# An AdaLN block with attention and a mixture of experts: five expert units whose rows are complete early, per-batch statistics, and a later modulation

## The chip, the cores and the metric

The kernel runs on one core of a Trainium2 chip. The metric is device microseconds of that core for one execution, as a median of several runs. TensorE (PE) does the matrix products, VectorE (DVE), ScalarE (ACT) and GpSimd (POOL) the work on tiles, SyncE (SP) issues most of the transfers. Every engine runs its own instructions in the order in which they were written and waits for the others on semaphores.

## What is computed

Four batches of 1024 rows of 128 numbers go through one transformer block:

```python
mod = (silu(c) @ wmod).reshape(4, 6, 1, -1)          # sa, ca, ga, sb, cb, gb
ga, gb = sign(ga)*max(|ga|, .25), sign(gb)*max(|gb|, .25)
h = layernorm(x) * (1 + ca) + sa
x = x + ga * attention(h)                            # 16 heads of width 8, full softmax
h = layernorm(x) * (1 + cb) + sb
x = x + gb * ffn(h)                                  # 8 experts, 128 -> 512 -> 128, exact gelu
# ffn: gates = (h @ gate_w + gate_b) / temperature; top 2 experts, softmax of their two gates
```

All of it is in float32 accuracy: the attention scores from three bfloat16 parts, the experts' products from a high and a low part (three passes of the PE for each product).

## The kernel before

**Sizes.** A batch is `KG = 2` groups of `G = 512` rows, so there are `NG = 8` groups (g). A (batch, head) pair is one step of attention, `HEADS = 64` steps (n). The 8192 (row, chosen expert) entries are sorted by expert in DRAM (`rows_dram`, a region of `REGION` rows for each expert) and worked on in `UNITS = 23` units (u) of `BLK = 512` rows of one expert, the most that 8192 entries in 8 experts can need.

**Start.** SP loads the inputs. DVE takes the row statistics of all 32 tiles (`row_stats`, L970, two loops), joins them (`row_moments`), POOL takes the inverse root (`rstd_of`, L540), then DVE normalises groups 0 and 1, works out the gates `ga` (`gates`, L952 to L963) and enters a loop over the other groups: `normalise_rows` (L991), and `split_qv` (L1012 to L1025), which moves v out of PSUM and splits q in three parts. PE makes the modulation of the first layer norm and of `ga` (L1400, L1402), transposes the attention weights, makes the three modulations of the second part (L1413), and then transposes the rows (L1423) and makes q, k and v (L1429 to L1434). One semaphore, `w_loaded`, counts all 13 small loads, and PE waits for all of them ahead of the weights' transposes.

**Attention.** In each step PE makes the scores twice (once for the row maxima two heads ahead, L1465, once for the exponentials, L1476) and the products with v (L1490). DVE reduces the maxima (L1044), ACT takes the exponentials (L862). Small extra work is put at numbered places of a step by the dictionaries `score_extra` and `max_extra`: the shift, the outputs, and, from step 16 on, for the batch that is finished (r), its turn, projection, second layer norm, router and ranks, so that POOL sends the rows of batches 0 to 2 to `rows_dram` during attention (L694). ACT writes the transposed maxima once in each step (L804).

**Between attention and the experts.** The last batch has its turn after the last step: output, `turn_out` (L1521), `project_out` (L1531), statistics, `rows_made_here` on DVE (L1264, L1270), `turn_rows` (L1543), `router` (L1553), top 2 on DVE (L1095 to L1147), `ranks` (L1562, L1563), positions (L1187). Then DVE works out from the totals where each expert's rows end (`ends_at`, L1305) and which block each of the 23 units takes (`unit_at`, L1309 to L1319). SP clears 512 rows behind each expert's end (`clear_rows`, L414, eight transfers), while POOL sends the last batch's rows in 16 indirect transfers (L694). When all have landed, SP loads the first unit's rows (`load_x`, L470). `load_w1` (L475) and `load_w2` (L481) load a unit's weights; each load first reads a row number or an expert number out of SBUF into SP's registers.

**Units.** PE's order is `x_columns(0)`, `up(0)`, `x_columns(1)`, and then for each u: `up(u+1)`, `x_columns(u+2)`, `y_back(u-1)`, `down(u)` (L1616, L1627, L1649, L1639). ACT makes the high part of the rows (`x_parts`, L882), the gelus (L891, L893) and the output with its bias (L901); DVE the low parts (`x_lows`, L1337 to L1340; `low_parts`, L1329, L1331) and the weighted rows (`scale_rows`, L1349), which POOL scatters to `y_dram` (L739, four transfers for each unit). Rows and weights have two buffers each, and so have the outputs (`y_rows`). At the end SP reads `y_dram` back, DVE adds the two entries of each row, and the result is stored.

## Time and profile before

| | us |
|---|---|
| median of 3 runs | 999.76 |
| lowest and highest run | 998.41, 1000.4 |
| the profiled execution, its own time | 998.36 |
| its span in the trace | 996.5 |
| PE, DVE, ACT, POOL busy | 870.6, 815.9, 738.5, 379.8 |

The trace is of one execution; 1.86 us of its time lie outside its span. A line of the timeline has the start, the length, the engine and line, the operation with out<-in, the shape, the number of instructions merged, and in brackets the idle time before it with what ended it. Lengths of merged instructions cover all of them. An "L" number is a line of the kernel before unless the text says otherwise.

### The profile page before, as it was taken

To read this page: it belongs to the slowest core of one execution; us is meant where nothing else is said; L and a number is where in the kernel's file an instruction comes from. 1 tells how busy PE (TensorE), PEld (TensorE's weight loads), DVE (VectorE), ACT (ScalarE), POOL (GpSimd) and SP (SyncE) were. 2 spreads that over 40 slices of the span, in tenths; PEclk is the share of its full clock that TensorE was granted. 3 is DMA by queue.
4 is the path that set the end of the run, shared out by engine and by line. 5 is a ranking of instruction groups with operands and counts; after the bars stand their busy time and mean duration, and the time that the engine had idled before them with its cause. 6 is when DMAs were issued, how large, how long until landed. Compare 5 with 4: busy or idle time off the path is not lost.

```text
span 996.5 us, 20818 instructions
## 1 busy us (share of the span) xinstructions
PE 870.6 (87%) x7443; PEld 363.1 (36%) x7443; DVE 815.9 (82%) x1167; ACT 738.5 (74%) x1423; POOL 379.8 (38%) x743
## 2 busy tenths in 40 slices
PE   4769999999999999999999999999994059999960
PEld 3431222222332322232332223232223048888850
DVE  6889999999899899999989999989924237777745
ACT  1653999999889889989988998987991047777740
POOL 4451342211317035342513433522341505666670
PEclk9775999999999999999999999999996569999985
DMA  3252112002101101300110220120020537777726
GB/s 117 99 179 58 27 33 85 26 18 69 43 18 63 40 20 54 100 19 18 64 45 27 67 71 20 28 81 2 12 76 1 181 93 227 230 239 244 236 71 253
DMA packets 48308, 83.58 MB, mean 84 GB/s; under 512 B 11604, under 2 KB 22671, under 8 KB 48208
## 3 DMA queue, kind: packets, MB, share of 16 engines
q1 hardware_dynamic: 43216, 73.80, 23.6%
q0 software_dynamic: 4992, 8.48, 2.5%
q8 instruction: 59, 0.97, 0.4%
q14 instruction: 41, 0.34, 0.1%
HBM read 54.19 MB, written 29.48 MB: 84 GB/s over the span
## 4 chain that ended last, share of the span: by engine, by line
PE 56%; ACT 18%; DVE 15%; issue 5%; POOL 3%; DMA 2%; DVEq 1%; SPq 0%; POOLq 0%; ACTq 0%
ACT probs L862 17%; PE psum L1490 17%; PE psum L1476 16%; DVE nmax L1044 8%; PE psum L1627 7%; PE psum L1639 6%; PE psum L1509 2%; POOL rows_dram L694 1%; PE psum L1465 1%; PE psum L1616 1%; POOL y_dram L739 1%; PE psum L1553 1%; PE psum L1531 1%; PE psum L1649 1%; ACT pv_sb L809 1%
## 5 line engine op out<-in xcount | busy, mean ns | idle before, releaser
L1044 DVE TENSOR_REDUCE nmax<-psum 128x1 f32<-128x1024 f32 x512 | 596.6, 1216 | 40.7 <-PE psum L1465 39.7
L862 ACT ACTIVATE probs<-psum 128x512 f32<-128x512 f32 x1024 | 559.2, 594 | 63.3 <-PE psum L1476 56.3
L1465 PE MATMUL psum<-k_stack,q_stack 48*128 48x512 bf16 x1024 | 334.9, 392 | 9.7 <-DVE nmax L1044 6.4
L1476 PE MATMUL psum<-q_stack,k_stack 51*128 51x512 bf16 x1024 | 332.7, 386 | 10.0 <-ACT probs L862 3.7
L1490 PE MATMUL psum<-probs,v_stage 128*32 128x256 f32 x4096 | 328.7, 393 | 0.7
L570 POOL CAST nmax_p<-nmax 128x8 bf16<-128x8 f32 x64 | 12.1, 190 | 399.3 <-DVE nmax L1044 399.3
L1476 PEld LDWEIGHTS psum<-q_stack,k_stack 51*128 51x128 bf16 x1024 | 71.7, 93 | 231.0 <-ACT probs L862 177.6
L1490 PEld LDWEIGHTS psum<-probs,v_stage 128*32 128x32 f32 x4096 | 81.7, 108 | 195.1 <-ACT probs L862 153.4
L739 POOL DMA_INDIRECT y_dram<-y_rows,unit_to x92 | 98.5, 1071 | 74.8 <-DVE y_rows L1349 52.7
L1331 DVE TENSOR_TENSOR hid_hl<-hid,hid_hl 128x512 fp32r<-128x512 f32 x92 | 63.7, 693 | 40.7 <-ACT hid_hl L893 39.1
L1465 PEld LDWEIGHTS psum<-k_stack,q_stack 48*128 48x128 bf16 x1024 | 68.3, 93 | 31.6 <-DVE nmax L1044 24.1
L694 POOL DMA_INDIRECT rows_dram<-row_buf,pos x64 | 62.5, 976 | 38.5 <-issue 21.1
L1627 PE MATMUL psum<-xuT,w1u 128*128 128x512 f32 x276 | 71.9, 412 | 3.8 <-issue 2.3
L1639 PE MATMUL psum<-hid_hl,w2u 128*128 128x512 f32 x276 | 70.2, 403 | 0.0
L891 ACT ACTIVATE hid<-psum,w1u 128x512 f32<-128x512 f32 x92 | 60.9, 689 | 5.0 <-PE psum L1627 4.6
L1627 PEld LDWEIGHTS psum<-xuT,w1u 128*128 128x128 f32 x276 | 54.2, 198 | 18.0 <-issue 4.4
L1639 PEld LDWEIGHTS psum<-hid_hl,w2u 128*128 128x128 f32 x276 | 50.3, 189 | 10.4
L901 ACT ACTIVATE yT<-psum,w2u 128x512 f32<-128x512 f32 x23 | 15.8, 689 | 36.2 <-PE psum L1639 36.2
L1616 PE MATMUL psum<-ident,xu 128*128 128x128 f32 x92 | 14.3, 279 | 27.2 <-DMA xu<-rows_dram 27.2
L1337 DVE TENSOR_TENSOR xuT<-psum,xuT 128x512 fp32r<-128x512 f32 x23 | 15.9, 691 | 26.9 <-ACT xuT L882 26.6
L882 ACT ACTIVATE xuT<-psum 128x512 fp32r<-128x512 f32 x23 | 13.7, 598 | 31.2 <-PE psum L1616 28.9
L893 ACT ACTIVATE hid_hl<-psum,w1u 128x512 fp32r<-128x512 f32 x46 | 31.7, 688 | 0.0
(192 smaller groups left out, 717.4 us busy)
## 6 DMA issues: line engine op xcount, KB each, us to landing
w1u<-w_dram SPq DMA_DIRECT2D x23, 514.0 KB, 4.6
w2u<-w_dram SPq DMA_DIRECT2D x23, 512.5 KB, 5.1
xu<-rows_dram SPq DMA_DIRECT2D x23, 260.0 KB, 2.7
w_dram<-w_parts SPq DMA_DIRECT2D x8, 514.0 KB
w_dram<-w_parts SPq DMA_DIRECT2D x8, 512.5 KB
w_raw<-in_L_ffn_W SPq DMA_DIRECT2D x16, 256.0 KB, 3.1
y_in<-y_dram SPq DMA_DIRECT2D x8, 512.0 KB, 7.0
q_dram<-q_parts SPq DMA_DIRECT2D x8, 384.0 KB, 2.9
```

Of the source, the lines that this page charges most:

```text
L694: nc.gpsimd.indirect_dma_start(rows_dram, bass.IndirectOffsetOnAxis(ap=pos[:, pair % 2, n, at:at + 1], axis=0), row_buf[:, r, n, t, :], No ...
L739: nc.gpsimd.indirect_dma_start(y_dram, bass.IndirectOffsetOnAxis(ap=unit_to[:, u, t:t + 1], axis=0), y_rows[:, q, t, :], None, bounds_chec ...
L862: nc.scalar.activation(probs[:, kt % RING, half * 512:(half + 1) * 512], score_bank("score", n, j), ACT.Exp, scale=SCALE).then_inc(score_r ...
L891: ins = nc.scalar.activation(hid[:, fc, :], bank(fc), ACT.Gelu, bias=bias)
L893: ins = nc.scalar.activation(hid_hl[:, q, 0, fc, :], bank(fc), ACT.Gelu, bias=bias)
L1044: nc.vector.tensor_reduce(nmax[:, m % SLOTS, qt:qt + 1], both, AX.X, ALU.max, negate=True).then_inc(max_read, 1)
L1331: nc.vector.tensor_tensor(low, hid[:, fc, :], high.bitcast(F32), ALU.subtract).then_inc(low_done, 1)
L1465: ins = mm(max_bank("max", m, qt, half=half), q_stack[rows_of(s, 0, ROWS), place(s), qt * P:(qt + 1) * P], k_stack[rows_of(s, 0, ROWS), pl ...
L1476: mm(score_bank("score", n, 2 * kt + half), k_stack[rows_of(s, 0, KROWS), place(s), kt * P:(kt + 1) * P], q_stack[rows_of(s, 0, KROWS), pl ...
L1490: last = mm(bank(PV)[32 * j:32 * j + 32, 0:PVW], v_stage[:, s, kt, :], probs[:, kt % RING, j * PVW:(j + 1) * PVW], start=kt == 0 and s % 2 ...
L1627: ins = mm(bank(fc), w1u[:, q, a * F + fc * P:a * F + (fc + 1) * P], xuT[:, q, b, :], start=j == 0, stop=j == 2)
L1639: ins = mm(bank(4), w2u[:, q, a * F + fc * P:a * F + (fc + 1) * P], hid_hl[:, q, b, fc, :], start=fc + j == 0, stop=fc == FC - 1 and j == 2)
```

## The change

It has three parts.

**Five full units.** Three batches give 6144 entries, so however they fall on the eight experts, at least `FULL = 5` blocks of 512 rows are filled when batch 2 has been sent. In step 60 PE sums the counts of the first three batches (`sums`, one product of 8 columns), ACT copies them, and DVE works out in six pieces (`full_blocks` to `full_placed`, seven instructions) which blocks are full (`full_at`). These are units 0 to 4; the other 18 are placed after the last batch as before, less the blocks taken. SP loads the first of them as soon as the first half of the last batch's rows is made and the rows of batches 0 to 2 have landed. PE, ACT and DVE run the start of unit 0 between the pieces of the last batch's router and ranks, and units 0 to 4 before they need what the last batch sends. `x_columns(5)`, `x_parts(5)` and `x_lows(5)` come behind `down(3)` instead of ahead of it. `y_rows` has four buffers instead of two.

**Statistics of batch 0 first.** DVE takes the statistics of 8 tiles, then their moments, then normalises groups 0 and 1; the 24 tiles of the other batches and their moments come after that, ahead of the loop. The attention weights have a semaphore of their own (`w_raw_loaded`). v leaves PSUM in one instruction instead of four.

**Second modulation in attention.** The twelve products L1413 and the three copies L762 move to steps 1 to 3 of attention, place 11. The gates `ga` are made by POOL in step 11 instead of by DVE in the start, and POOL's `wo_ga` and `gaboB` (L585, L586) in step 12; its work for the second part moves to steps 1, 7 and 10.

```diff
+    FULL = -(-((B - 1) * S * 2 - E * (BLK - 1)) // BLK)
+    YRING = 4
...
+        for n in range(3):
+            score_extra[n + 1, 11] = ("modulation", n)
...
+        score_extra[HEADS - 4, 2] = ("sums", 0)
...
# SP
             sp.wait_ge(w_stored, 32 * (E + 1))
-            sp.wait_ge(ends_ready, 1)
-            for e in range(E):
-                clear_rows(sp.value_load(ends_at[0:1, e:e + 1], min_val=0, max_val=E * REGION))
-            sp.wait_ge(units_ready, 1)
...
+            sp.wait_ge(full_ready, 1)
+            sp.wait_ge(last_rows_made, 1)
+            for r in range(ROW_RING):
+                sp.wait_ge(rows_sent[r], EARLY * KG // ROW_RING * 2 * GT * 16)
...
+            load_x(0)
             load_w1(0)
+            load_x(1)
             load_w2(0)
             load_w1(1)
+            load_w2(1)
+            load_x(2)
+            sp.wait_ge(ends_ready, 1)
+            for e in range(E):
+                clear_rows(sp.value_load(ends_at[0:1, e:e + 1], min_val=0, max_val=E * REGION))
+            load_x(3)
+            load_w1(2)
+            load_w2(2)
+            load_x(4)
+            load_w1(3)
+            load_w2(3)
+            load_w1(4)
+            sp.wait_ge(units_ready, 1)
             sp.wait_ge(rows_cleared, (E + 1) * 16)
             for r in range(ROW_RING):
                 sp.wait_ge(rows_sent[r], NG // ROW_RING * 2 * GT * 16)
...
+            load_x(FULL)
+            load_w2(4)
...
# PE
+            def late_modulation(n):
+
+                pe.wait_ge(score_read, score_at["modulation", n] + 1)
+                for b in range(B):
+                    last = mm(score_bank("modulation", n)[:, b * D:(b + 1) * D], silu_b[:, b, :],
+                              wmod[:, (3 + n) * D:(4 + n) * D], start=True, stop=True)
+                last.then_inc(score_ready, 1)
...
             for u in range(UNITS):
                 if u + 1 < UNITS:
                     up(u + 1, (u + 1) % 2)
-                if u + 2 < UNITS:
+                if u + 2 < UNITS and u + 2 != FULL:
                     x_columns(u + 2, u % 2)
+                if u == 1:
+                    pe.wait_ge(units_ready, 1)
                 if u:
                     y_back(u - 1, (u - 1) % 2)
                 down(u, u % 2)
+                if u + 2 == FULL:
+                    x_columns(u + 2, u % 2)
```

**DVE in the start.** Before, behind the moments of all tiles (`xn` are normalised rows, eight tiles for groups 0 and 1, then the loop):

```order
L984 TENSOR_SCALAR mean<-mean 128x32
L949 COPY mod_c<-psum 128x4
L950 TENSOR_SCALAR mod_c<-psum 128x4
L991 TENSOR_SCALAR xn<-x_sb,mean,rstd 128x128 x8
L955 RECIPROCAL rtemp<-tempB 128x1
L959 TENSOR_SCALAR gate_t<-psum 128x512
L960 TENSOR_SCALAR gate_t<-psum 128x512
L961 TENSOR_TENSOR gate_t<-psum,gate_t 128x512
L962 TENSOR_SCALAR gate_t<-gate_t 128x512
L963 SCALAR_TENSOR_TENSOR gaB<-gate_t 128x512
```

After, with its own line numbers:

```order
L1037 TENSOR_SCALAR mean<-mean 128x8
L1015 COPY mod_c<-psum 128x4
L1016 TENSOR_SCALAR mod_c<-psum 128x4
L1044 TENSOR_SCALAR xn<-x_sb,mean,rstd 128x128 x8
L1082 RECIPROCAL rtemp<-tempB 128x1
L1023 BN_STATS stats<-x_sb 128x6 x24
L1030 TENSOR_TENSOR mean<-stats 128x24
L1031 TENSOR_TENSOR var<-stats 128x24
L1032 TENSOR_TENSOR var<-stats 128x24
L1033 TENSOR_TENSOR var<-var 128x24
L1034 TENSOR_SCALAR var<-var 128x24
L1035 SCALAR_TENSOR_TENSOR var<-var 128x24
```

Between the first normalised rows and the loop now stand 24 statistics and their moments instead of the gates.

**PE between attention and the units.** Before, from the last `turn_rows` on (`hT` are the turned rows, `chosen` and `counts` the ranks' inputs):

```order
L1543 MATMUL psum<-ident,row_buf 128x128 x8
L1553 MATMUL psum<-gate_w,hT 128x8 x8
L1562 MATMUL psum<-chosen,before 128x64
L1563 MATMUL psum<-counts,ones_b 128x64
L1604 MATMUL psum<-counts,ones_b 128x8
L1616 MATMUL psum<-ident,xu 128x128 x4
L1627 MATMUL psum<-xuT,w1u 128x512 x12
```

After:

```order
L1636 MATMUL psum<-ident,row_buf 128x128 x8
L1716 MATMUL psum<-ident,xu 128x128 x4
L1646 MATMUL psum<-gate_w,hT 128x8 x8
L1727 MATMUL psum<-xuT,w1u 128x512 x12
L1655 MATMUL psum<-chosen,before 128x64
L1656 MATMUL psum<-counts,ones_b 128x64
L1757 MATMUL psum<-counts,ones_b 128x8
```

The first unit's transposes now stand ahead of the router, and its twelve products ahead of the ranks.

**DVE at the same place.** Before:

```order
L1187 CAST pos<-pos_f 128x16
L1305 TENSOR_TENSOR ends_at<-psum,e_first 128x8
L1309 TENSOR_TENSOR flags<-psum,block_at 128x64
L1312 SCALAR_TENSOR_TENSOR order<-ones_f,flags 128x64
L1313 SCALAR_TENSOR_TENSOR picked<-order,unit_no,flags 128x64
```

After:

```order
L1243 CAST pos<-pos_f 128x16
L1378 TENSOR_TENSOR hid_hl<-hid,hid_hl 128x512 x2
L1376 CAST hid_hl<-hid 128x512
L1378 TENSOR_TENSOR hid_hl<-hid,hid_hl 128x512
L1376 CAST hid_hl<-hid 128x512
L1378 TENSOR_TENSOR hid_hl<-hid,hid_hl 128x512
L1384 TENSOR_TENSOR xuT<-psum,xuT 128x512
L1386 COPY unit_w<-xu 128x4
L1387 COPY unit_to<-xu 128x4
L1436 TENSOR_TENSOR ends_at<-psum,e_first 128x8
```

The ends of the experts' rows are now worked out behind the low parts of unit 0 and of unit 1's rows.

**SP at the clears**, after the change; a `TENSOR_LOAD` reads a number for the transfer below it. The last load ahead of the clears and the first clear:

```order
L471 TENSOR_LOAD full_at
L471 ISA x2
L482 ISA
L482 DMA xu<-rows_dram 128x520
L511 TENSOR_LOAD ends_at
L511 ISA x2
L428 ISA
L428 DMA rows_dram<-no_rows 128x520
```

The last clear and the two loads behind it, the rows of unit 3 and `w1` of unit 2:

```order
L511 TENSOR_LOAD ends_at
L511 ISA x2
L428 ISA
L428 DMA rows_dram<-no_rows 128x520
L471 TENSOR_LOAD full_at
L471 ISA x2
L482 ISA
L482 DMA xu<-rows_dram 128x520
L475 TENSOR_LOAD full_at
L475 ISA x2
L487 ISA
L487 DMA w1u<-w_dram 128x1028
```

The eight clears stood ahead of every unit's load; now the loads of units 0 and 1 stand ahead of them, and those of units 2 to 4 behind.

## Rows read from the trace of the kernel before

**Rows 1.** Windows: PE, PEld, DVE, ACT, POOL busy; granted clock, DMA share, GB/s.

```profile
780.00:790.00 10.00, 0.00 (x0) 0.00 (x0) 0.81 (x4) 0.00 (x0) 7.81 (x8) 0.50 0.69 247
```

**Rows 2.** Timeline of PE from the last router to the sixth unit.

```profile
769.59 3.58 PE L1553 MATMUL psum<-gate_w,hT 128*128 128x8 f32 x16 [0.69 <-ACT hT L827]
777.47 0.23 PE L1562 MATMUL psum<-chosen,before 128*128 128x64 bf16 x1 [4.30 <-DVE counts L1147]
...
804.93 1.09 PE L1616 MATMUL psum<-ident,xu 128*128 128x128 f32 x4 [27.16 <-DMA xu<-rows_dram]
807.52 5.08 PE L1627 MATMUL psum<-xuT,w1u 128*128 128x512 f32 x12 [1.50 <-DVE xuT L1337]
...
815.38 4.59 PE L1627 MATMUL psum<-xuT,w1u 128*128 128x512 f32 x12 [2.34 <-issue]
...
842.47 2.96 PE L1627 MATMUL psum<-xuT,w1u 128*128 128x512 f32 x12
```

**Rows 3.** Timeline of SP: the eight clears.

```profile
780.40 8.71 SPq L414 DMA_DIRECT2D rows_dram<-no_rows  x8
```

**Rows 4.** DMA issues from 765 to 815 us: count, KB each, us to landing.

```profile
w1u<-w_dram SPq DMA_DIRECT2D x2, 514.0 KB, 5.0
xu<-rows_dram SPq DMA_DIRECT2D x3, 260.0 KB, 2.7
```

**Rows 5.** Timeline of POOL: first and last of 16 row sends; a send of outputs.

```profile
780.01 1.11 POOL L694 DMA_INDIRECT rows_dram<-row_buf,pos  x1 [17.05 <-DVE pos L1187]
...
799.09 0.96 POOL L694 DMA_INDIRECT rows_dram<-row_buf,pos  x1 [0.30 <-issue]
...
832.08 1.19 POOL L739 DMA_INDIRECT y_dram<-y_rows,unit_to  x1 [0.30 <-issue]
```

**Rows 6.** Timeline of DVE: the last batch's first group of rows, and the ends.

```profile
764.17 1.14 DVE L1270 SCALAR_TENSOR_TENSOR row_buf<-h_t,rstd,shB 128x128 f32<-128x128 f32 x4
...
779.14 0.16 DVE L1305 TENSOR_TENSOR ends_at<-psum,e_first 128x8 int32<-128x8 f32 x1
```

**Rows 7.** Timeline of ACT: the last ranks, gelu's table, the first gelu.

```profile
777.79 0.22 ACT L837 ACTIVATE rank_raw<-psum 128x64 f32<-128x64 f32 x1 [2.69 <-PE psum L1604]
...
806.67 1.28 ACT L891 ACT_TABLE_LOAD   x1
809.18 0.69 ACT L891 ACTIVATE hid<-psum,w1u 128x512 f32<-128x512 f32 x1 [1.22 <-PE psum L1627]
```

**Rows 8.** Timeline of DVE in the start: statistics and normalised rows.

```profile
8.83 1.96 DVE L970 BATCH_NORM_STATS2 stats<-x_sb  x8 [0.59 <-DMA x_sb<-in_L_attn_x]
...
15.88 2.06 DVE L970 BATCH_NORM_STATS2 stats<-x_sb  x8 [0.39 <-issue]
...
21.64 2.14 DVE L991 TENSOR_SCALAR xn<-x_sb,mean,rstd 128x128 f32<-128x128 f32 x8 [1.92 <-POOL rstd L540]
...
27.13 1.11 DVE L991 TENSOR_SCALAR xn<-x_sb,mean,rstd 128x128 f32 x4
```

**Rows 9.** Groups of POOL up to 75 us, shapes apart: busy, mean ns, idle.

```profile
L540 POOL TENSOR_TENSOR rstd<-vareps,mhalf 128x24 f32<-128x24 f32 x1 | 4.2, 4158 | 0.0
...
L540 POOL TENSOR_TENSOR rstd<-vareps,mhalf 128x8 f32<-128x8 f32 x1 | 1.7, 1676 | 0.1
```

**Rows 10.** Timeline of PE: second modulation, and a projection inside attention.

```profile
15.36 5.20 PE L1413 MATMUL psum<-wmod,silu_b 128*128 128x128 f32 x24
...
267.72 1.16 PE L1531 MATMUL psum<-wo_ga,kf 128*128 128x128 f32 x8
```

**Rows 11.** Timeline of ACT: one line in each step of attention.

```profile
239.24 0.25 ACT L804 ACTIVATE nmaxT<-psum 24x128 bf16<-24x128 bf16 x1
248.78 0.26 ACT L804 ACTIVATE nmaxT<-psum 24x128 bf16<-24x128 bf16 x1
259.33 0.25 ACT L804 ACTIVATE nmaxT<-psum 24x128 bf16<-24x128 bf16 x1
270.27 0.25 ACT L804 ACTIVATE nmaxT<-psum 24x128 bf16<-24x128 bf16 x1
```

356 lines of the change are left out of this document (208 added, 148 removed).

## The prediction

> **What bounds the kernel now.** The reader should look at three stretches, each for what ends its last wait. First the chain between attention and the experts: PE's router starts at 769.59 us, its ranks at 777.47, and the next thing that PE does is the transpose of the first unit's rows at 804.93, after 27.16 us of waiting for the load of these rows [rows 2]. In these 27 us POOL sends 16 times, from 780.01 to 799.09, a send every 1.27 us [rows 5], and PE does nothing while the DMA engines move 247 GB/s at a share of 0.69 [rows 1]. Behind it PE has the expert units without a gap: `up(1)` starts at 815.38 and `up(5)` at 842.47, and from there one unit follows another. Four units take 27.1 us there, 1.6 of it because the first group of products is slow (4.59 instead of 2.96): 6.4 to 6.5 for one, and that is what PE needs. So whatever brings `up(5)` forward brings the end forward by as much, since POOL's last sends and the reading back follow PE's last units as before. Second the start: DVE normalises its first rows at 21.64 and enters its loop at 27.13 [rows 8]. Third attention, where a step is 9.5 us and extra work makes it longer [rows 11].
>
> **Term 1, the first five units.** I follow the order of the change with the lengths of before; times are those of the old trace, as if nothing ahead had moved.
>
> SP may load as soon as the first group of the last batch's rows is made, 764.17 + 1.14 = 765.3 [rows 6]. From the end of `ends_at` (779.30) to the first clear SP took 1.1 us [rows 3, 6], and the eight clears, each with a number read out of SBUF, take 8.71 us, 1.19 from one to the next [rows 3]. The loads are of the same kind, so the rows of unit 0 are issued at 766.4 and land 2.7 later [rows 4], at 769.1; its `w1` is issued at 767.6 and lands at 772.6 (5.0, [rows 4]).
>
> PE: the transposes of unit 0 take 1.09 [rows 2] and stand ahead of the router, which so starts at 770.3 instead of 769.6 and ends at about 773.9. `up(0)` follows: 5.08 us, as it is at the low clock (0.50, 1.2 GHz [rows 1]) [rows 2], to 779.0. The counts are ready at 778.1, so the ranks come at 779.0, 1.5 us later than before. The price of the two edits is these 1.5 us for all that hangs on the ranks: POOL sends from 781.5 to 800.6, and its rows have landed for SP at about 803.7 (before: SP's wait was over 3 us after the last send began).
>
> ACT copies the ranks until 779.5 and then loads gelu's table, 1.28 us, which before stood under PE's first products [rows 7]; now it ends at 780.8 and gelu starts. Before, from the first gelu (809.18) to `up(1)` (815.38) it took 6.2 us [rows 2, 7], for that needs all gelus of unit 0, its low parts and the low part of unit 1's rows. So `up(1)` starts at 787.0, 28.4 us sooner than before.
>
> But this is not what is kept. `ends_at` now stands behind that low part in DVE's queue, so it is ready at about 787.5 instead of 779.3, and SP's eight clears run from 788.6 to 797.0. Behind them in SP's queue are the rows of unit 3 (798.2) and `w1` of unit 2 (799.4), which lands at 804.4. PE has finished `up(1)` and `down(0)` at about 794.7 (4.6 at the low clock, then 0.4 and 2.9; a group of twelve products at the high clock is 2.96 [rows 2]). It waits 9.7 us for `w1`: **the new wait on which the result depends most.** After it `up(2)` runs at the low clock again, so `up(3)` starts 6.5 + 1.8 later, at 812.7. `w2` of unit 3 waits for unit 1's output to leave PSUM (813.4) and `w1` of unit 4 is issued behind it at 815.7, lands at 820.7, and `up(4)` starts then, 1.5 us after PE could. `up(5)` comes 6.5 us later, plus 1.8 because its rows are transposed directly ahead of it instead of one group of products earlier (before, at the first unit, 2.6 us lie between the transposes' start and the products [rows 2]): 829.0. Before it was 842.47. **Term: −13.5 us.** The rows that `up(5)` needs were sent by 803.7 and are asked for at 816.9, so the sends themselves are hidden with 13 us to spare where SP issues, and 19 where PE needs them. Bounds: without the 9.7 us of waiting it is −23; with each group of products behind `up(2)` at the low clock, −4.
>
> **Term 2, the second modulation in attention.** In the start it costs PE 5.20 us [rows 10], but PE then waits for DVE anyway, so taking it away there gives nothing. In attention PE, DVE and ACT are all close to full. Eight of these records (one of three parts) are what a projection is, 1.16 us [rows 10], and ACT copies 0.6. A step without extra work takes 9.54 us (239.24 to 248.78); with the turn (four records and a copy) the next takes 10.55, and with turn and projection 10.94 [rows 11]: the extra work is paid for nearly whole. Three times 1.15: **+3.4 us**. Bounds: 1.8 (a third of it hidden each time) and 6 (the 5.20 of the start, and the copies). The gates on POOL cost nothing: POOL is idle for most of a step, and the work that used them first comes in step 17.
>
> **Term 3, the full blocks.** Seven small instructions of DVE in step 60. One such instruction is 0.16 [rows 6], most are twice as long: 1.1 to 2.2 us in a step where DVE has little room. **+0.8**, bounds 0 and 2.2.
>
> **Term 4, the start.** Eight statistics take 1.96 from 8.83 on, and from the end of the last statistics (17.94) to the first normalised rows (21.64) it was 3.7 us [rows 8]. So the first rows are normalised at 14.5 instead of 21.6. But the loop needs the other 24 tiles: 14.5 + 2.14 for the two groups, 24 statistics at 0.245 are 5.9, to 22.7 with the reciprocal; then moments and root, 3.7 again with POOL's root over 24 columns (4.16) instead of 8 (1.68) [rows 9]: the loop starts at 28.9, 1.8 later than now (27.13). The gates, whose place the statistics take, and POOL's roots of the other tiles had been under work that was there anyway. Given back: in the loop's first pass q, k and v of group 0 are long done, and v leaves in one instruction, some 0.2 less for each of eight groups, about 1.8 in all by estimate. **0 us**, bounds −7.1 (the lead of the first rows is kept) and +1.8.
>
> **Sum.** The profiled execution took 998.36 (span 996.5), 1.4 below the median of the runs, whose spread is 998.4 to 1000.4. 998.4 − 13.5 + 3.4 + 0.8 + 0 = **989 us**.
>
> **A rule against this change.** In the old trace the 16 row sends run while DVE is idle, 1.27 us apart; a send of outputs, beside a busy DVE, is 1.49 from the one behind it (1.19 + 0.30, [rows 5]), so 16 of them would take 3.5 us more, well inside the 13. The Trainium skill, page "SBUF — State Buffer", section "SBUF: two separate sides", states that while VectorE runs an instruction in a mode that uses both ports, GpSimd cannot write the descriptors of its own transfers, and gives 620 ns that became about 3100 beside a copy. The trace's 0.22 us more for a send has the sign of it, and a fifth of an instruction's length.
>
> **The rivals.**
> *No wait for `w1(2)`* (979 us). If SP gets through the clears much faster, or `ends_at` is ready early, PE goes on from 794.7. Against it: the order of SP's queue, and the 8.71 us. 989 − 9.7.
> *The start keeps its lead* (984 us). If POOL's root or the statistics hide better than I think, PE's and ACT's part of group 0 and 1 done early pulls the loop ahead by 5 us. Against it: the loop needs rows of group 2, whose root cannot be there before 28.5.
> *The low clock stays through the five units* (998 us). It is 0.50 at 780 to 790 [rows 1]. The groups `down(1)`, `up(3)`, `down(2)`, `up(4)`, `down(3)` would each take 5.08 instead of 2.96: 10.6, less the 1.5 that PE waits anyway. Before, the second group of products was already followed by fast ones; against it. The Trainium skill's page "TensorE: Matmul & The Clock Gate", section "HAM oscillation — how this bites in real kernels", tells of loops in which each wait for a transfer sends the array back to the low clock; here that would be the waits for `w1(2)` and `w1(4)`, and I have it once, in `up(2)`.
> *The sends become the bound, and the kernel slower* (1004 us). POOL's 16 sends stand beside DVE's work for units 0 to 3. PE needs their rows at about 827; that is met as long as a send comes every 2.47 us. From 3.2 us for each on, `up(5)` is so late (838) that the 4.2 us of terms 2 and 3 are not earned: the kernel is slower than before. If each waits for two groups of DVE like the 1.14 of [rows 6], it is 3.55: the last at 834.8, `up(5)` at 843.9, and 998.4 + 4.2 + 1.4 = 1004. What the Trainium skill's page "SBUF — State Buffer" states of a held port would lead here at its strongest. The 1.49 of [rows 5] speaks against it. In between (2.5 to 3.2 each) lies 994.
>
> **How the numbers follow.** The forecast 0.50 (by itself 985 to 993); no wait 0.13; the lead kept 0.12; low clock 0.08; sends a little late 0.05, and the bound 0.06; terms 2 and 3 at their upper ends (993) 0.06. The range that holds 8 in 10 goes from 977 to 997. A measurement of this kernel can tell 0.2%, 2 us, from no change. Faster by more than that (under 997.8 against the median): all but the last rival and most of the low clock's, 0.88; within it 0.05; slower 0.07.
>
> **What would show it.** In the trace after: the first rows normalised at about 14.5 but the loop at 28.9; three steps of attention longer by some 1.1; ranks at 1.5 later than before, counted from the router; a wait of PE of 8 to 11 us for `w1u` ahead of `up(2)`, right behind SP's clears; then no wait for rows; 16 sends 1.3 to 1.5 us apart. If PE goes into `up(2)` without that wait, or attention grows by over 6 us, or the start is shorter by over 3, the forecast is wrong in that term.

## The result and the profile after

The changed kernel took 986.08 us (median of 4, 984.25 to 989.37), the kernel before 1000.08 beside it (median of 4, 998.41 to 1000.95): a ratio of 0.9866, 95% interval 0.9836 to 0.9895. That is 1.3% less; the forecast was 989.0, with a range of 977 to 997. The profiled execution took 984.25, with a span of 982.4 against 996.5: 14.1 us less, and these are what the rest of the section divides.

| stretch, in the profiled executions | before | after | difference |
|---|---|---|---|
| start of the program to the first line of maxima on ACT (`nmaxT`) | 83.35 | 79.53 | −3.8 |
| from there to the 64th line of maxima, the last | 648.57 | 651.09 | +2.5 |
| from there to `up(5)` | 110.55 | 96.19 | −14.4 |
| from `up(5)` to the end of the span | 154.03 | 155.59 | +1.6 |

**The five units.** The timeline of PE of the kernel after, from the rows of unit 0 to `up(5)` (start, length, engine, line, operation; in brackets how long the engine had been idle and what ended that), answers to [rows 2]:

```profile
768.12 1.12 PE L1716 MATMUL psum<-ident,xu 128*128 128x128 f32 x4 [0.49 <-DMA xu<-rows_dram]
769.03 3.42 PE L1646 MATMUL psum<-gate_w,hT 128*128 128x8 f32 x16
772.30 5.16 PE L1727 MATMUL psum<-xuT,w1u 128*128 128x512 f32 x12
777.31 0.20 PE L1655 MATMUL psum<-chosen,before 128*128 128x64 bf16 x1
...
785.09 5.46 PE L1727 MATMUL psum<-xuT,w1u 128*128 128x512 f32 x12 [7.05 <-DVE xuT L1384]
...
802.01 5.49 PE L1727 MATMUL psum<-xuT,w1u 128*128 128x512 f32 x12 [8.12 <-DMA w1u<-w_dram]
...
811.16 2.89 PE L1727 MATMUL psum<-xuT,w1u 128*128 128x512 f32 x12
...
818.44 3.05 PE L1727 MATMUL psum<-xuT,w1u 128*128 128x512 f32 x12 [0.71 <-DMA w1u<-w_dram]
...
826.81 3.05 PE L1727 MATMUL psum<-xuT,w1u 128*128 128x512 f32 x12 [1.60 <-DMA w1u<-w_dram]
```

The wait of 27.16 us for the first rows is 0.49. `up(0)` stands between router and ranks, and `up(1)` runs at 785.09, where before it was 815.38. Then comes the new wait, 8.12 us for `w1` of unit 2, and behind it a group of twelve products at 5.49 instead of about 3. The next rows say where the wait comes from: DVE's sum `ends_at` (now behind the low parts of unit 0 and of unit 1's rows), and SP's timeline.

```profile
785.05 0.16 DVE L1436 TENSOR_TENSOR ends_at<-psum,e_first 128x8 int32<-128x8 f32 x1
```

```profile
785.98 8.79 SPq L428 DMA_DIRECT2D rows_dram<-no_rows  x8
795.67 0.36 SPq L482 DMA_DIRECT2D xu<-rows_dram  x1
796.80 0.35 SPq L487 DMA_DIRECT2D w1u<-w_dram  x1
...
815.29 0.34 SPq L482 DMA_DIRECT2D xu<-rows_dram  x1
```

The clears begin 0.8 us after `ends_at`, take 8.79 us ([rows 3] had 8.71, from 780.40), and `w1` of unit 2 leaves behind them and behind the rows of unit 3, 5.2 us before `up(2)`. The last of the rows above is the transfer for unit 5, the first that needs all sends. The sends on POOL, as in [rows 5]:

```profile
779.79 1.11 POOL L743 DMA_INDIRECT rows_dram<-row_buf,pos  x1 [18.10 <-DVE pos L1243]
...
783.75 1.48 POOL L743 DMA_INDIRECT rows_dram<-row_buf,pos  x1 [0.30 <-issue]
...
799.96 0.96 POOL L743 DMA_INDIRECT rows_dram<-row_buf,pos  x1 [0.30 <-issue]
```

Beside DVE's and ACT's work on the first units two of the sixteen sends took 1.48 us and the others about what they took before: from the first send to the start of the last it was 20.17 us, before 19.08.

**Attention.** A step is counted here by ACT's lines of maxima, as the time from one line to the next: step 1 goes from the first line to the second. The code's extra work of step n so falls into step n+2 of this count. Three steps carry a part of the second modulation. ACT's line of maxima at the two ends of the first of them, in the kernel after (to be read like [rows 11]):

```profile
98.83 0.25 ACT L859 ACTIVATE nmaxT<-psum 24x128 bf16<-24x128 bf16 x1
109.58 0.26 ACT L859 ACTIVATE nmaxT<-psum 24x128 bf16<-24x128 bf16 x1
```

Steps 3, 4 and 5 take 10.75, 11.12 and 10.74 us; in the kernel before 9.55, 9.93 and 9.54: +3.6. Steps 54 and 62 are 0.3 and 0.5 longer (10.21 and 10.47 instead of 9.93), which is +0.8. Two steps went the other way: step 58 had taken 13.44 and took 11.92, and step 2 took 0.25 less. Both differ between profiles of the same code as well, so these 1.8 us are not put down to the change; the last section comes back to them. All of the new work for the full blocks on DVE, the seven instructions, lies in step 62 (710.61 to 721.08). The first and the last of them:

```profile
710.99 0.22 DVE L1250 TENSOR_TENSOR full<-sums_so_far,block_end 128x64 f32<-128x64 f32 x1
...
718.38 0.15 DVE L1277 TENSOR_TENSOR full_at<-unit_f,block_none 128x2 int32<-128x2 f32 x1
```

**The start.** DVE of the kernel after, which answers to [rows 8]:

```profile
13.82 2.14 DVE L1044 TENSOR_SCALAR xn<-x_sb,mean,rstd 128x128 f32<-128x128 f32 x8 [1.87 <-POOL rstd L575]
...
15.95 4.72 DVE L1023 BATCH_NORM_STATS2 stats<-x_sb 128x6 f32<-128x128 f32 x24
...
27.23 1.43 DVE L1044 TENSOR_SCALAR xn<-x_sb,mean,rstd 128x128 f32 x4 [5.11 <-POOL rstd L575]
```

The first rows are normalised 7.8 us earlier, and the loop starts at 27.23 where it was 27.13. The 3.8 us lie inside the loop, before DVE's first maximum (70.20 before, 66.38 after). The copy of the values out of PSUM between the two, as a group of DVE, first of the kernel before (27 to 70.3 us), then of the kernel after (27.1 to 66.5): shapes and count, then busy us and mean ns, then idle us ahead of them.

```profile
L1012 DVE TENSOR_TENSOR v_all<-psum,bvB 128x128 f32 (+1 forms) x32 | 7.0, 280 | 5.4 <-PE psum L1434 5.4
```

```profile
L1062 DVE TENSOR_TENSOR v_all<-psum,bvB 128x512 f32 (+1 forms) x8 | 5.5, 684 | 3.7 <-PE psum L1528 3.7
```

The values leave PSUM in one instruction instead of four (−1.5 us), DVE waits less for them (−1.7), and its eight subtractions for `qf` took 7.3 instead of 8.4 (−1.1); the normalised rows took 0.5 more (10.8 and 11.3). That makes −3.8.

### The profile page after: what moved, and what is told of

Same layout as the page of the kernel before. It is cut to its first block, busy times and chain, and to the rows that moved or that the text cites. A ratio compares the mean times of both kernels' runs of the same rounds, so it can differ in the third digit from the quotient of the medians.

```text
span 982.4 us, 20726 instructions
## 1 busy us (share of the span) xinstructions
PE 872.7 (89%) x7444; PEld 364.1 (37%) x7444; DVE 810.9 (83%) x1150; ACT 739.4 (75%) x1425; POOL 389.7 (40%) x750
## 4 chain that ended last, share of the span: by engine, by line
PE 55%; ACT 17%; DVE 15%; issue 5%; DMA 4%; POOL 2%; SPq 1%; DVEq 0%; POOLq 0%; ACTq 0%
PE psum L1583 18%; PE psum L1569 17%; ACT probs L928 16%; DVE nmax L1100 9%; PE psum L1727 6%; PE psum L1739 4%; DMA w1u<-w_dram 2%; PE psum L1602 2%; PE psum L1558 1%; POOL y_dram L794 1%; DVE stats L1023 1%; PE psum L1646 1%; PE psum L1716 1%; PE psum L1624 1%; ACT pv_sb L864 1%
## 5 line engine op out<-in xcount | busy, mean ns | idle before, releaser
L1727 PE MATMUL psum<-xuT,w1u 128*128 128x512 f32 x276 | 75.5, 427 | 17.8 <-DMA w1u<-w_dram 10.7
L743 POOL DMA_INDIRECT rows_dram<-row_buf,pos x64 | 63.7, 996 | 39.5 <-issue 21.1
L1739 PE MATMUL psum<-hid_hl,w2u 128*128 128x512 f32 x276 | 70.3, 403 | 0.0
L859 ACT ACTIVATE nmaxT<-psum 24x128 bf16<-24x128 bf16 x64 | 16.3, 255 | 11.2 <-PE psum L1592 11.2
L1602 PE MATMUL psum<-ident,pv_sb 128*128 128x128 f32 x128 | 22.8, 300 | 0.5 <-ACT pv_sb L864 0.5
```

Of the source, the lines that this page charges most:

```text
L743: nc.gpsimd.indirect_dma_start(rows_dram, bass.IndirectOffsetOnAxis(ap=pos[:, pair % 2, n, at:at + 1], axis=0), row_buf[:, r, n, t, :], No ...
L1602: last = mm(o_ps[:, :, t, :], pv_sb[:, m % 2, t * P:(t + 1) * P], ident[:, :], start=True, stop=True)
L1727: ins = mm(bank(fc), w1u[:, q, a * F + fc * P:a * F + (fc + 1) * P], xuT[:, q, b, :], start=j == 0, stop=j == 2)
L1739: ins = mm(bank(4), w2u[:, q, a * F + fc * P:a * F + (fc + 1) * P], hid_hl[:, q, b, fc, :], start=fc + j == 0, stop=fc == FC - 1 and j == 2)
```

## Experiments

All are edits of the changed kernel unless the text says otherwise. Each was timed beside the kernel before on the same chip, so the ratios can be compared with one another and with 0.9866 of the change. The kernel before had medians of 998.93, 999.9 and 999.47 us in the three groups of runs.

The last table of this section gives the boundary of every profile, the stretch from ACT's last line of maxima to `up(5)`, a measure in which the drift of attention drops out. The times themselves carry that drift.

**1. The five units undone.** SP's early transfers, PE's `x_columns(0)` and `up(0)` and the parts of ACT and DVE go back behind the clears and the last sends; start and attention stay as changed. The edit, shortened:

```diff
 # SyncE
-load_x(0); load_w1(0); load_x(1); load_w2(0); load_w1(1); load_w2(1); load_x(2)
 sp.wait_ge(ends_ready, 1)
 ... (clears)
-load_x(3); load_w1(2); load_w2(2); load_x(4); load_w1(3); load_w2(3); load_w1(4)
+load_w1(0); load_w2(0); load_w1(1)   # all others behind the last send
 # TensorE
-x_columns(0, 0); router(B - 1); up(0, 0); ranks(B - 1)
+router(B - 1); ranks(B - 1); x_columns(0, 0); up(0, 0)
```

> The changed kernel with its first five units put back behind the last batch: SP clears, waits for all rows and then loads; PE, ACT and DVE take unit 0 behind ranks and units' numbers, as before the change. The full blocks are still worked out, the start and the modulation stay changed. If the early units are what the 14 us come from (in the two traces the first products of unit 5 come 14.4 us earlier counted from the last step of attention): 997 to 1000 us, with PE waiting 27 us for the first rows again. Rival, that the start and attention brought most of it: below 993 us.

Measured: 999.24 us (997.18 to 1002.96), ratio 1.0005, interval 0.9993 to 1.0017. PE's timeline shows the old wait again:

```profile
808.29 1.08 PE L1697 MATMUL psum<-ident,xu 128*128 128x128 f32 x4 [27.28 <-DMA xu<-rows_dram]
```

So the whole gain is that of the five units. Start and attention together are worth nothing: what the start gives (first maxima at 79.14 in this profile) attention takes. The four buffers of `y_rows` stay in this kernel; what they give to the early units was not tested by itself.

**2. `w1` of unit 2 ahead of the wait for `ends_at`.**

```diff
             load_x(2)
+            load_w1(2)
             sp.wait_ge(ends_ready, 1)
...
             load_x(3)
-            load_w1(2)
             load_w2(2)
```

> One line of the changed kernel moved: SP issues w1 of unit 2 ahead of the eight clears instead of behind them. If the 8.1 us that PE waits ahead of up(2) are the place in SP's queue, w1 is issued at about 784 and lands by 790, up(2) starts at about 794 right behind down(0), the wait for w1 of unit 3 is under 4 us and the end comes 7 to 8 us sooner: 977 to 979 us. Rival, that clears and row sends take the bandwidth so that w1 would land late wherever it is issued: up(2) at 800 or later and less than 2 us gained, 983 to 987 us.

Measured: 979.71 us (977.68 to 979.95), ratio 0.9801, interval 0.9784 to 0.9819: 6 us less than the change, and 0.7 above the upper end of what was expected. PE and SP of this kernel:

```profile
797.23 2.96 PE L1727 MATMUL psum<-xuT,w1u 128*128 128x512 f32 x12
802.82 0.66 PE L1716 MATMUL psum<-ident,xu 128*128 128x128 f32 x4 [2.64 <-DMA xu<-rows_dram]
...
803.67 4.59 PE L1739 MATMUL psum<-hid_hl,w2u 128*128 128x512 f32 x12
```

```profile
786.98 0.34 SPq L487 DMA_DIRECT2D w1u<-w_dram  x1
789.70 8.63 SPq L428 DMA_DIRECT2D rows_dram<-no_rows  x8
799.15 0.36 SPq L482 DMA_DIRECT2D xu<-rows_dram  x1
```

The wait for `w1(2)` is gone, and `up(2)` has its 2.96. But the rows of unit 3 are still behind the clears, PE waits 2.64 for them and the next group is slow (4.59): 6.4 us of boundary are won, where the wait and the slow `up(2)` together were 10.6.

**3. `ends_at` ahead of the low parts.** One instruction of DVE moves; SP's order stays.

```diff
+            dve.wait_ge(score_ready, score_at["totals",] + 1)
+            nc.vector.tensor_tensor(ends_at[:, :], ...).then_inc(ends_ready, 1)
             low_parts(0, 0, range(FC))
             x_lows(1, 1)
-            dve.wait_ge(score_ready, score_at["totals",] + 1)
-            nc.vector.tensor_tensor(ends_at[:, :], ...).then_inc(ends_ready, 1)
```

> One instruction of the changed kernel moved: DVE makes the ends of the experts' rows ahead of the low parts of unit 0, SP's order stays. If the place of that instruction in DVE's queue is what makes the clears late, they begin at about 780.2 instead of 786.0, w1 of unit 2 is issued at 791 and lands at 795.5 to 796, up(2) starts then: 6 us gained, 979 to 981 us. Rival (bandwidth, now shared by sends, clears and weights at once): w1 takes 7 us or more to land and the gain is under 3 us.

Measured: 974.13 us (972.82 to 975.24), ratio 0.9752, interval 0.9735 to 0.9769: 12 us less than the change, twice what was expected. SP's clears and the transfer behind them, and then PE:

```profile
778.85 8.70 SPq L428 DMA_DIRECT2D rows_dram<-no_rows  x8
...
789.51 0.35 SPq L487 DMA_DIRECT2D w1u<-w_dram  x1
...
796.66 0.34 SPq L487 DMA_DIRECT2D w1u<-w_dram  x1
```

```profile
794.44 3.04 PE L1727 MATMUL psum<-xuT,w1u 128*128 128x512 f32 x12 [1.54 <-DMA w1u<-w_dram]
...
802.19 3.06 PE L1727 MATMUL psum<-xuT,w1u 128*128 128x512 f32 x12 [1.00 <-DMA w1u<-w_dram]
...
817.42 3.00 PE L1727 MATMUL psum<-xuT,w1u 128*128 128x512 f32 x12 [1.99 <-DMA w1u<-w_dram]
```

The clears are 7.1 us earlier, of which 0.85 are the earlier end of attention, and with them everything behind. What had not been expected is the length of `up(2)`: after a wait of 1.54 us it takes 3.04, after the 8.12 of the changed kernel 5.49. The window from 800 to 810 us of the two kernels shows it as the clock (PE, PEld, DVE, ACT and POOL busy, the granted clock, share of DMA, GB/s), the changed kernel first:

```profile
800.00:810.00 10.00, 7.99 (x27) 6.46 (x28) 2.63 (x6) 4.29 (x7) 0.92 (x1) 0.62 0.46 176
```

```profile
800.00:810.00 10.00, 9.00 (x44) 7.04 (x43) 6.95 (x15) 5.89 (x10) 5.46 (x5) 1.00 0.55 181
```

The granted clock is at 1.00, the higher level, where the changed kernel has 0.62. A shorter wait is so worth more than its length: 6.6 us less of waiting, and 2.4 of a slow group. In the boundary 8.5 us are won (96.2 and 87.7); the profiles differ by 2.1 more in stretches that the edit does not touch (0.7 in the start, 0.1 in attention, 1.2 behind `up(5)`, rounded each), and the medians by 12, as the profiled execution of the change was the fastest of its four.

**4. `w1(2)` and the rows of unit 3 among the clears**, with `ends_at` ahead as in 3.

```diff
             for e in range(E):
+                if e == 2:
+                    load_w1(2)
+                if e == 5:
+                    load_x(3)
                 clear_rows(...)
-            load_x(3)
-            load_w1(2)
```

> On the changed kernel: ends_at ahead of the low parts of unit 0 on VectorE (as in ends_ahead), and on SyncE w1(2) put behind the second of the eight clears and x of unit 3 behind the fifth. Theory A (w1(2) ahead of all clears costs 3.6 us of clears, since the weights' buffer comes free only with unit 0's last gelu, at about 781; among the clears it costs nothing, and x of unit 3 leaves the queue at about 786 instead of 788.38): TensorE waits neither for w1(2) nor for x of unit 3; up(2) begins at about 792 instead of 794.44 and up(3) has no wait of 1.0 us; 970 to 973, 1 to 4 us below ends_ahead (974.1). Rival B (the next transfers in the queue, w2(2) and w1(3), leave SyncE when they did, and become the ones waited for): 973 to 976, the same as ends_ahead.

Measured: 976.51 us (974.03 to 984.39), ratio 0.9781, interval 0.9749 to 0.9813: not faster than 3, and the expectation of 970 to 973 missed. It is nearest to Rival B (973 to 976, missed by 0.5), and the profile shows the mechanism that Rival B names, in SP's and PE's timelines:

```profile
787.18 0.37 SPq L487 DMA_DIRECT2D w1u<-w_dram  x1
...
798.60 0.36 SPq L493 DMA_DIRECT2D w2u<-w_dram  x1
...
800.92 0.34 SPq L487 DMA_DIRECT2D w1u<-w_dram  x1
```

```profile
796.98 2.95 PE L1729 MATMUL psum<-xuT,w1u 128*128 128x512 f32 x12
...
806.19 4.54 PE L1729 MATMUL psum<-xuT,w1u 128*128 128x512 f32 x12 [2.55 <-DMA w1u<-w_dram]
```

`up(0)` is at 775.92 here and at 771.43 in experiment 3. Counted from it, `up(2)` comes at 21.1 instead of 23.0, but `w1` of unit 3 is issued at 25.0 instead of 25.2: it stands in SP's queue behind `w2(2)`, whose buffer is free only once the output of unit 0 has left PSUM. So `up(3)` waits 2.55 instead of 1.00 and then runs at 4.54. PE arrives earlier at the same transfer, waits longer, and pays for it with a slow group.

**5. The second modulation back in the start.** Its twelve products (24 records in the trace) go behind q, k and v of group 0 into three banks, and ACT copies them there; the three entries in attention's list go.

```diff
-        for n in range(3):
-            score_extra[n + 1, 11] = ("modulation", n)
...
+            x_rows(1, 1)
+            qkv(0, 0)
+            pe.wait_ge(ga_copied, 1)
+            for n in range(3):
+                for b in range(B):
+                    last = mm(bank(3 + 2 * n)[:, b * D:(b + 1) * D], silu_b[:, b, :], wmod[:, ...])
+            last.then_inc(modB_mm, 1)
```

> The twelve products and three copies of the second modulation are taken out of steps 1 to 3 of attention and put into the start, behind q, k and v of group 0, where PE waits 7.6 us for group 2's rows in the trace after. If the three steps are 1.2 us longer because of them (10.75, 11.12 and 10.74 against 9.55 and 9.93 elsewhere), they are back at 9.5 to 9.9 and the kernel gains 3.6 us: 981 to 983 us, the loop of the start beginning at 27.2 as now. Rival, that those steps are long for another reason (POOL's work, loads of the stacks): no gain, 985 to 987 us.

Measured: 983.23 us (981.62 to 984.72), ratio 0.9837, interval 0.982 to 0.9854, 2.9 below the change and 0.2 above the expectation's upper end; the two intervals overlap a little. Step 3 in its profile, on ACT:

```profile
99.63 0.25 ACT L860 ACTIVATE nmaxT<-psum 24x128 bf16<-24x128 bf16 x1
109.18 0.26 ACT L860 ACTIVATE nmaxT<-psum 24x128 bf16<-24x128 bf16 x1
```

Steps 3, 4 and 5 take 9.55, 9.93 and 9.54: to the hundredth what the kernel before had, while the first maxima come at 79.66 instead of 79.53. By this one pair of profiles the 5.2 us of products cost 0.1 in the start, and 3.6 in attention. The other profiles say that the start pays more. ACT's third line of maxima, where step 3 begins, is at 97.97 to 100.45 (mean 99.25) in the seven profiles that have the start of the change, and at 99.63, 100.85 and 102.78 (mean 101.09) in the three that have this edit and not edit 6. By these means some 1.8 of the 3.6 us are left, an estimate from few and scattered profiles.

**6. All statistics first**, which undoes that part of the start: 32 groups of statistics, one set of moments, then GpSimd's power in two parts.

```diff
-            rstd_of(1, slice(0, PT))
-            rstd_of(2, slice(PT, NT))
+            rstd_of(1, slice(0, PT), slice(PT, NT))
...
-            for g in range(KG):
+            for g in range(NG):
                 last = row_stats(g)
```

> One edit on the changed kernel: VectorE takes the statistics of all 32 groups and their moments before the first normalised rows (as the kernel before did), and GpSimd raises them to the power in two parts (8 columns, then 24). Theory A (the stretch of 24 statistics 4.72 us, seven moments of 0.2 us and the 5.11 us wait for GpSimd's 4.20 us power stand between the first normalised rows and the loop in the changed kernel): the first normalised rows move from 13.82 to about 18.9, and the loop begins at 22 to 24 instead of 27.23, because the power of 24 columns then runs beside them; the first row of maxima comes 3 us earlier than at 79.53, and the time is 981 to 984 (3 us below the changed kernel). Rival B (TensorE and ScalarE, which got their first rows 7.8 us earlier, used that lead inside the loop): the time is 985 to 988, the same or slower.

Measured: 985.11 us (982.08 to 986.77), ratio 0.9869, interval 0.9837 to 0.9901, so in time not told apart from the change. In time that is what rival B had; in the profile the start is as theory A had it (DVE: first normalised rows, the loop, the first maxima):

```profile
18.46 2.14 DVE L1043 TENSOR_SCALAR xn<-x_sb,mean,rstd 128x128 f32<-128x128 f32 x8 [1.92 <-POOL rstd L575]
23.45 1.15 DVE L1043 TENSOR_SCALAR xn<-x_sb,mean,rstd 128x128 f32 x4 [2.79 <-POOL rstd L575]
...
63.53 22.52 DVE L1095 TENSOR_REDUCE nmax<-psum 128x1 f32<-128x1024 f32 x19 [0.22 <-PE psum L1553]
```

The first maxima come 2.8 us sooner than in the changed kernel (66.38). It is lost again in two places: steps 2 and 26 of attention took 10.89 and 13.41 (in the changed kernel 10.01 and 11.91), and in the boundary a wait of 1.94 us for `w1(4)` is followed by a group of 4.58, where the changed kernel had 0.71 and 3.05. Both are of the kind that the last section speaks of. What is shown is that statistics of batch 0 first does not make the start shorter; whether putting them all first makes the kernel faster stays open.

**7. Sends later.** GpSimd writes zeros to an unused tile ahead of the sixteen sends, 20 or 44 times.

```diff
+            pool.wait_ge(pos_ready, B)
+            for _ in range(44):            # 20 in the other
+                link(nc.gpsimd.memset(idle_t[:, :], 0.0))
```

> On the changed kernel GpSimd writes zeros to an unused tile 44 times (128x512, estimated 0.5 us each from the zeroing of 128x2048 in 1.80 us) before the sixteen sends of the fourth batch, so that these run at about 802 to 822 instead of 779.79 to 799.96. Theory A (in the changed kernel SyncE reaches its wait for all rows only behind w1(4) at 813.90, so the sends have about 12 us of slack, and only what goes beyond it is paid, at up(5) and after): x of unit 5 is issued at about 826 instead of 815.29, and the time is 992 to 998, 6 to 12 us above the changed kernel. Rival B (something ahead of unit 5 waits for the sends or for what GpSimd queues behind them, the sends of y): 1004 to 1010, the whole 22 us. Rival C (five early units cover all of it): 985 to 988.

> As send_22, with 20 writes of zeros ahead of the sends. In send_22 the 44 writes cost 12 us of time. Theory A (slack: only what goes beyond SyncE's arrival at its wait for all rows, 12 us behind the last send, is paid): nothing, 984 to 988. Rival B (the sends' delay is paid from its first us, at half rate, 12 of 22): about 991.

Measured with 44 writes: 998.12 us (993.88 to 1001.99), ratio 0.9987, interval 0.9964 to 1.001; with 20 writes: 982.84 us (980.75 to 987.16), ratio 0.9839, interval 0.9814 to 0.9865. POOL with 44 writes, SP with 44, and then POOL with 20:

```profile
782.23 26.23 POOL L788 MEMSET idle_t<- 128x512 f32 x44 [17.19 <-DVE pos L1247]
...
828.39 0.95 POOL L744 DMA_INDIRECT rows_dram<-row_buf,pos  x1 [0.31 <-issue]
```

```profile
831.60 0.34 SPq L483 DMA_DIRECT2D xu<-rows_dram  x1
```

```profile
790.73 1.11 POOL L744 DMA_INDIRECT rows_dram<-row_buf,pos  x1 [0.30 <-POOL idle_t L788]
```

With 20 writes the first send is 11 us later than in the changed kernel (790.73, 779.79), and that costs nothing: the time is 3 us below the change, its interval overlaps, and it even lies below the 984 to 988 that were expected. The 44 writes take 26.2; SP has issued `w1(4)` at 815.36 and then stands 16 us at its wait for the sends, until the rows of unit 5 leave (the second fence). Counted from the last line of maxima (734.45 here, 730.62 in the changed kernel) the last send is 24.6 us later and the rows of unit 5 leave 12.5 later, so 12.1 us were slack. The price, 12 us, is about what stands out beyond the slack: 9.3 in `up(5)`, the rest in what comes behind it (158.2 us to the end instead of 155.6).

**8. Combinations.** `best_b` is edits 2, 3 and 5; `best_c` those and 6; `pair` is 3 and 5; `best_f` is 4, 5 and 6.

> Three edits on the changed kernel together: the sum ends_at ahead of the low parts of unit 0 on VectorE, the weight transfer w1(2) ahead of SyncE's wait for ends_at, and the second modulation made in the products ahead of the loop and not in attention steps 3 to 5. Theory A (each removes a different wait): ends_at ahead has already made the wait for w1(2) 1.5 us long, so the transfer ahead of it is worth at most those 1.5 us and the 1.0 us behind it; the modulation's products give back 3.5 us; 974.1 less 1.5 to 2.5 less 3.5: 967 to 970. Rival B (with w1(2) ahead, x of unit 3 becomes the last to arrive, as it did with that edit alone, where TensorE waited 2.64 us for it and then ran slow): 970 to 973.

> The three edits of best_b and the edit of stats_all. Theory A (the start and the boundary are independent stretches, so gains add): 3 us below best_b, 964 to 967. Rival B (the start's lead is used up by another wait in the first passes): equal to best_b within 1 us.

> Two edits on the changed kernel: ends_at ahead of the low parts (as in ends_ahead) and the second modulation in the products ahead of the loop (as in mod_in_gap), with the order on SyncE as it is. Theory A (the attention steps and the boundary are independent, and the third edit, w1(2) ahead of the clears, was what made best_b slower than ends_ahead): 974.1 less 3: 970 to 973. Rival B (the modulation's edit shifts something in the boundary, as its own profile with up(4) at the low clock hinted): 975 to 979, as best_b's 977.6.

> All four edits that gained or may gain: ends_at ahead, w1(2) and x of unit 3 among the clears, the second modulation ahead of the loop, all statistics first. Theory A (the gains add: 3 us for the modulation, 2 to 3 us for the statistics, against between): 964 to 968. Rival B (an early first row of maxima is given back in steps 2 or 26 of attention, as in the profile of stats_all): equal to the better of between and pair less at most 1 us, 969 to 972.

Measured: `best_b` 977.6 us, ratio 0.9795 (0.9769 to 0.9822); `best_c` 975.85 us, 0.9797 (0.9759 to 0.9836); `pair` 973.5 us, 0.9738 (0.972 to 0.9756); `best_f` 977.45 us, 0.9782 (0.9763 to 0.9801). None came out as theory A had it: `pair` missed its upper end by 0.5 us, the others by 7.6 to 9.5, and `best_b` and `best_f` are above their rivals' numbers too; `best_c` is 1.8 below `best_b`, which their intervals do not tell apart. `pair` is the fastest, 12.6 us below the change and 26 below the kernel before, but its interval lies mostly within that of experiment 3 (0.9735 to 0.9769): the modulation's 3 us are not shown a second time. In its profile the start is the longest of all changed kernels (first maxima at 81.52), which takes back what steps 3 to 5 give. Edit 2 on top of them is a loss. In `best_b` `w1(2)` ahead of the clears waits for its buffer, which is free with the last gelu of unit 0, and the clears start at 782.45 instead of 778.85. The rows of unit 3 are behind them again; PE, of `best_b`:

```profile
797.37 0.66 PE L1727 MATMUL psum<-ident,xu 128*128 128x128 f32 x4 [2.93 <-DMA xu<-rows_dram]
...
798.22 4.59 PE L1750 MATMUL psum<-hid_hl,w2u 128*128 128x512 f32 x12
```

The boundary of the profiles, from the last line of maxima to `up(5)`, and the units' groups that ran at the low clock behind `up(1)`:

| kernel | last maxima | `up(5)` | between | slow groups |
|---|---|---|---|---|
| the kernel before | 731.92 | 842.47 | 110.6 | none |
| the change | 730.62 | 826.81 | 96.2 | `up(2)` |
| `units_late` | 735.17 | 847.52 | 112.4 | none |
| `w1_ahead` | 734.57 | 824.38 | 89.8 | `down(1)` |
| `ends_ahead` | 729.77 | 817.42 | 87.7 | none |
| `between` | 734.26 | 822.81 | 88.6 | `up(3)` |
| `mod_in_gap` | 729.29 | 828.08 | 98.8 | `up(2)`, `up(4)` |
| `stats_all` | 730.10 | 829.30 | 99.2 | `up(2)`, `up(4)` |
| `pair` | 730.94 | 820.62 | 89.7 | `up(2)` |
| `best_b` | 729.03 | 821.09 | 92.1 | `down(1)`, `up(4)` |
| `best_c` | 726.87 | 816.88 | 90.0 | `down(1)` |
| `best_f` | 731.24 | 819.69 | 88.5 | `up(3)` |
| `send_10` | 730.20 | 827.32 | 97.1 | `up(2)` |
| `send_22` | 734.45 | 839.95 | 105.5 | `up(2)`, `up(4)`, `up(5)` |

## Why the prediction came out as it did

The time was 2.9 us below the forecast and inside its own range of 985 to 993. The sum was built on a profiled execution, and the profiled execution of the changed kernel is 4.7 below it, so one term was wrong although the range holds. Of the 4.7 us, 3.8 are term 4, 0.9 term 1, and 1.8 are steps 2 and 58 of attention, which the forecast could not have; the end, 1.6 longer, and 0.2 in attention took some of it back. Term by term, on the profiled executions:

- **Term 1, −13.5 forecast, −14.4 measured.** Its main step holds: SP's clears behind the late `ends_at` hold back `w1(2)`, PE waits 8.12 us (9.7 forecast), and `up(2)` runs at the low clock (5.49). Experiment 2 takes that wait away and experiment 3 shortens it to 1.54, and the time falls by 6 and 12. Two intermediate numbers were off. The low clock was not over after `up(0)`: `up(1)` took 5.46, and 4.6 had been put down. And ranks came 1.1 later, not 1.5, counted from the last maxima. The slack of the sends, 13 us where SP issues, is measured as 12.1.
- **Term 2, +3.4 forecast, +3.6 measured,** and experiment 5 gives the three steps their old lengths back. One reading beneath it was wrong. The interval of 10.55 us (248.78 to 259.33) holds no turn: ACT's first copy of one is at 262.51, so turn and projection both stand in the interval of 10.94, and plain intervals alternate between 9.54 and 9.93. That extra work is paid for nearly whole did not follow from these lines; it came out here, with 1.2 us for each step.
- **Term 3, +0.8 forecast, +0.5 measured for the new work.** The seven instructions, 1.7 us in all, stand in step 62 of this count, which is the code's step 60, where the forecast had them, and that step is 0.5 longer (10.47 instead of 9.93). The other 0.3 are in step 54, which holds none of them; what made it longer stays open. That the sum is +0.8 is in part luck.
- **Term 4, 0 forecast, −3.8 measured: this is the step that failed.** It was the sum of two errors of size. The loop was to start at 28.9, as the statistics were priced at 0.245 us each from groups with gaps between them, 5.9 for 24; they took 4.72, GpSimd's power was done at 26.7 and not at 28.5, and the loop started at 27.23. And the loop was to give back 1.8, of which only the fewer instructions for v were counted; they gave 1.5, and the shorter wait for v and the quicker subtraction, on which the forecast had nothing, gave 2.8 more, less 0.5 for the normalised rows. The forecast's own test, a start shorter by over 3 us, marks it as wrong. The rival in which the start keeps its lead has the right sign and the wrong reason: experiment 6 has no such early lead and is 2.8 us sooner still at the first maxima.
- **The end, 0 forecast, +1.6 measured.** "Whatever brings `up(5)` forward brings the end forward by as much" is short by that. In the other eleven profiles this stretch is 153.5 to 155.7 wherever the sends are not delayed by 44 writes, and for the kernel before 154.0, so most of it is probably scatter of single executions; that was argued, not shown.
- **The rivals.** No wait for `w1(2)` (979) did not come with this change; made by hand it is 979.7 in experiment 2, where a wait for rows and a slow `down(1)` took part of what it gave, so that the two numbers agree is in part luck. The low clock through the units (998) came only for one group in this profile, for none to two in the others and for three behind 44 writes, not for five. Sends that make the kernel slower needed 3.2 us for each; they are 1.27 apart, with two that take 1.48. The rule against this change had put 3.5 us more on the sixteen; it was 1.1. Experiment 7 shows the mechanism: it costs nothing until the slack is used up, and from there on nearly its whole length.

That the units alone carry the result was argued in the forecast (3.4 + 0.8 against 13.5) and is shown by experiment 1.

## What to carry to other kernels

When work is moved ahead into a wait, follow each engine's queue in order, and look above all for the small instruction that another queue waits for: `ends_at`, 0.16 us on DVE, stood behind 5 us of low parts, and putting it in front was worth 12 us of time, 8.5 of them in the boundary, almost as much as the whole change. With transfers in one queue and two buffers each, taking one transfer out of a jam only moves the wait to the next whose buffer is free last; a combination of edits has to be looked at by its new last wait, since gains on one queue need not add (experiments 3, 4 and 8). And price a wait of TensorE by its length plus the slow group that may follow it.

## What the runs showed of the hardware that was not expected

**A short wait may or may not cost a slow group.** In all these profiles a group of twelve products takes about 3 us at the high level of the clock and 4.3 to 5.5 where it begins at the low one. Among the first units' groups, directly behind waits for `w1` of 0.7 to 1.8 us the group was always at about 3; behind waits of 1.87, 1.94, 2.01, 2.12, 2.49, 2.55 and 2.58 us it took 4.3 to 4.6, and behind 1.99 in experiment 3 it took 3.00. So 1.3 us more of waiting, a difference found at a place that the edit does not touch (`w1(4)`: 0.71 of waiting in the changed kernel, 2.01 in experiment 5), grows to 2.6 us with the group behind it (3.05 and 4.33). The Trainium skill, page "TensorE: Matmul & The Clock Gate", section "HAM oscillation — how this bites in real kernels", describes a loop in which each wait for a transfer, there of about 3 to 5 us, sends the array back to the low clock. The traces agree for the waits of 7 to 9 us ahead of `up(2)` (4.5 to 5.5 for the group), show the same behind most waits of 1.87 to 2.58, and not behind those up to 1.82.

**In attention the clock fell while TensorE was fully busy.** In attention the steps that hold the same work repeat to 0.1 us over all profiles, except steps 2, 26, 42 and 58. Step 26 is 11.91 in the changed kernel and 13.45 in `w1_ahead`, whose attention has the same code. Windows of both at that place, the changed kernel first:

```profile
340.00:343.00 3.00, 3.00 (x38) 0.82 (x36) 3.00 (x5) 2.96 (x6) 0.98 (x5) 1.00 0.13 33
```

```profile
335.00:340.00 5.00, 5.00 (x50) 2.93 (x53) 2.50 (x3) 2.97 (x7) 0.00 (x0) 1.00 0.38 109
340.00:343.00 3.00, 3.00 (x22) 0.50 (x20) 2.36 (x3) 1.99 (x4) 0.00 (x0) 0.50 0.04 8
```

For some 3 us the granted clock is 0.50, the lower of the two levels, with PE busy for all of the five us ahead; 22 products are done where the other does 38, and 1.5 us are lost. Ahead of it stands a group of sixteen narrow products (128x8) in both kernels, so that alone does not decide it. Five of the profiles (`units_late`, `w1_ahead`, `between`, `send_22`, `best_f`) have it in both 26 and 42, `mod_in_gap` and `stats_all` in 26, and the kernel before in 58. With step 2, in which the clock rises to stay high for most of attention and which took 9.9 to 12.1, it makes up to 5 us between executions that differ in nothing there. What sets it off was not tried and stays open. It is why differences of 2 or 3 us, like those of experiments 5 and 6, are better judged by the lengths of the steps than by the time of the whole, with the start looked at over all profiles.
